# A slot without x moves from slot 32 to slot 4

## The diff under test

One number: the second slot without x is slot 4 and no longer slot 32. In slots 5 to 31 every third of x comes one slot later than before; slot 32 takes a third; from slot 33 on each slot has the third that it had.

```diff
         FIRST_ROUNDS = CB * BLOCK_ROUNDS
         SLOT_THIRD = THIRDS * FIRST_ROUNDS + 1
-        REST_SLOTS = (2, 32, 41)
+        REST_SLOTS = (2, 4, 41)
 
         def x_at(s):
             at = SLOT_THIRD + s - sum(rest <= s for rest in REST_SLOTS)
             return (at // THIRDS, at % THIRDS) if s not in REST_SLOTS else ((at + 1) // THIRDS, None)
```

## The computation

```python
mask = x.sum(-1) != 0                                # x: (512, 64, 768)
scores = where(mask, einsum('bld,d->bl', x, aw), -inf)
feature = einsum('bl,bld->bd', softmax(scores), x)   # (512, 768)
g_h = relu(einsum('bd,hdk->bhk', feature, gW1) + gb1)
gate = softmax(einsum('bhk,hke->bhe', g_h, gW2) + gb2)[arange(b), D]
h1 = relu((einsum('bd,edk->ebk', feature, eW1) + eb1) * inv1 + bn1_b)
h2 = relu((einsum('ebk,eko->ebo', h1, eW2) + eb2) * inv2 + bn2_b)
rep = einsum('be,ebo->bo', gate, h2)
out = softmax((einsum('bo,hoc->bhc', rep, hW) + hb)[arange(b), D])
```

## Baseline

| what | value |
|---|---|
| time, median of 3 runs | 577.0 us (576.61 to 577.19) |
| time of the profiled execution | 576.55 us |
| its span | 574.8 us |
| TensorE (PE) busy | 518.0 us, 90% |
| VectorE busy | 480.3 us, 84% |
| ScalarE busy | 459.4 us, 80% |
| moved by DMA | 167.61 MB, mean 292 GB/s |
| granted TensorE clock, mean | 0.948 |

### Profiler output for the unedited kernel

How to read it: one execution, slowest core, us unless ns; L and a number is a source line. 1 busy time by engine, 2 the same in 40 slices (tenths; PEclk the granted TensorE clock), 3 DMA queues, 4 the chain that set the end, 5 groups by cost and what they waited for, 6 DMA issues and landing times.

```text
span 574.8 us, 10788 instructions
## 1 busy us (share of the span) xinstructions
PE 518.0 (90%) x3978; PEld 406.5 (71%) x3978; DVE 480.3 (84%) x919; ACT 459.4 (80%) x959; POOL 88.3 (15%) x130
## 2 busy tenths in 40 slices
PE   2567767769999999999999999999999999999996
PEld 0111121336977787878888888889889989998996
DVE  8899999998999897979999999765477686668664
ACT  6889999997998998888999899645566666666662
POOL 4000000001213021211111211111212222222210
PEclk9966676898999999999999999999999999999998
DMA  8999999999999999999999974545545656575620
GB/s 336 381 401 401 401 400 402 401 391 399 405 390 394 387 389 389 390 395 393 377 324 392 382 260 120 173 125 171 167 146 178 208 167 202 165 211 163 197 90 0
DMA packets 51910, 167.61 MB, mean 292 GB/s; under 512 B 4629, under 2 KB 4741, under 8 KB 51858
## 3 DMA queue, kind: packets, MB, share of 16 engines
q1 hardware_dynamic: 35344, 100.68, 45.6%
q0 software_dynamic: 16512, 66.25, 34.3%
q10 hardware_dynamic: 2, 0.00, 0.0%
HBM read 166.91 MB, written 0.00 MB: 290 GB/s over the span
## 4 chain that ended last, share of the span: by engine, by line
PE 46%; ACT 3%; DVE 2%; issue 1%; ACTq 0%; DVEq 0%
PE banks L1001 9%; PE banks L991 8%; PE banks L992 8%; PE banks L993 8%; PE banks L1000 5%; PE banks L1099 3%; PE banks L998 2%; ACT copy_out L469 1%; PE banks L999 1%; ACT h L517 1%; DVE prod_out L712 1%; ACT whi L454 1%; PE banks L1169 1%; PE turn_ps L1134 0%; DVE wlo L700 0%
## 5 line engine op out<-in xcount | busy, mean ns | idle before, releaser
L712 DVE CUSTOM_DVE_ANT_0 prod_out<-xring,aw_bc 128x768 bf16<-128x768 f32 x256 | 233.5, 948 | 6.3 <-DMA xring<-in_r_x_dram 3.4
L469 ACT ACTIVATE copy_out<-xring 128x768 bf16<-128x768 f32 x256 | 212.7, 833 | 6.8 <-DMA xring<-in_r_x_dram 5.7
L700 DVE TENSOR_TENSOR wlo<-wraw,whi 128x1152 fp32r<-128x1152 f32 x106 | 142.7, 1352 | 31.0 <-ACT whi L454 30.8
L454 ACT ACTIVATE whi<-wraw 128x1152 fp32r<-128x1152 f32 x106 | 122.7, 1159 | 48.1 <-PE banks L993 27.3
L991 PE MATMUL banks<-feat,whi 128*128 128x256 f32 x441 | 127.5, 289 | 1.7 <-ACT w2raw L519 0.9
L993 PE MATMUL banks<-feat,wlo 128*128 128x256 f32 x441 | 124.7, 283 | 0.0
L992 PE MATMUL banks<-feat,whi 128*128 128x256 f32 x441 | 124.7, 283 | 0.0
L1099 PE MATMUL banks<-xring,pwin 128*32 128x385 f32 x992 | 112.1, 592 | 10.7 <-ACT pwin L487 10.6
L434 POOL DMA_DIRECT2D wraw<-in_L_rec_eW_dram x90 | 68.3, 759 | 245.7 <-DVE wlo L700 239.9
L991 PEld LDWEIGHTS banks<-feat,whi 128*128 128x128 f32 x441 | 84.4, 191 | 2.9 <-ACT w2raw L519 1.3
L992 PEld LDWEIGHTS banks<-feat,whi 128*128 128x128 f32 x441 | 84.5, 192 | 0.0
(11 more groups left out here) (138 smaller groups left out, 570.9 us busy)
## 6 DMA issues: line engine op xcount, KB each, us to landing
xring<-in_r_x_dram SPq DMA_DIRECT2D x128, 768.0 KB, 8.6
wraw<-in_L_rec_eW_dram POOLq DMA_DIRECT2D x90, 576.0 KB, 4.7
wraw<-in_L_rec_gW_dram POOLq DMA_DIRECT2D x16, 576.0 KB, 6.3
w2raw<-in_L_rec_eW_dram POOLq DMA_DIRECT2D x6, 576.0 KB, 7.8
w2raw<-in_L_rec_gW_dram POOLq DMA_DIRECT2D x1, 48.0 KB, 5.5
h<-in_L_rec_eb_dram POOLq DMA_DIRECT2D x1, 24.0 KB, 4.9
h<-in_L_rec_bn_g_dram POOLq DMA_DIRECT2D x1, 24.0 KB, 5.2
h<-in_L_rec_bn_b_dram POOLq DMA_DIRECT2D x1, 24.0 KB, 5.3
```

The costliest lines, as they stand in the source:

```text
L454: nc.scalar.activation(whi[:, split_slot(u), :, :], wraw[:, raw_slot(u), :, :], ACT.Copy).then_inc(hi_ready, 1)
L469: nc.scalar.activation(copy_out[:, t % 2, :], x_in[:, r % RING_ROUNDS, j, i, :], ACT.Copy, accum_out=rowsum[:, r % 2, t:t + 1]).then_inc(s ...
L700: nc.vector.tensor_tensor(wlo[:, split_slot(u), :, :], wraw[:, raw_slot(u), :, :], whi[:, split_slot(u), :, :].bitcast(F32), ALU.subtract) ...
L712: nc.vector.tensor_tensor_reduce(out=prod_out[:, t % 2, :], in0=x_in[:, r % RING_ROUNDS, j, i, :], in1=aw_bc[:, :], scale=1.0, scalar=0.0, ...
```

## On the chip

| kernel | median | runs |
|---|---|---|
| before | 576.67 us (576.40 to 578.22) | 13 |
| changed | 578.28 us (577.92 to 579.72) | 13 |

A forecast was written before the change was run, and what follows sets the result against it. It took TensorE to carry the time from the first slot, idling only where VectorE or ScalarE hands over late. 577.0 - 1.2 (early gain) + 1.8 (late loss) = 577.6 us, range 575.2 to 580.2 us.

The forecast's parts named there:

- That work is moved and not removed: Slot 4 onward: three tiles of x move later, costing VectorE about 2.85 us and ScalarE about 2.5 us.
- The early slots give back 1.2 us: Slots 1 to 6: TensorE loses 1.6 us in all; a slot without x there wins back about 1.2 us.
- the losses ahead of slot 4 stay: Slots before 4: TensorE's losses there remain, so about 1.2 us of the 1.6 us is won back.
- Of 2.85 us of new VectorE work late, 1.8 us are lost: Late slots, to the last x at about 350 us: TensorE loses 1.8 us of VectorE's added 2.85 us.
- the two slots by which weights are split ahead: Late slots: this lead of the split weights takes up the rest of 2.85 us beyond the 1.8 us lost.
- Slot 32 is where the engines catch up: Without slot 32's pause, VectorE and ScalarE carry 2.5 to 2.85 us more until slot 41 and on.
- the late term: Late slots: the loss counted against the early gain, 1.8 us.
- The rival: Split weights lead enough, early 1.6 us all kept: 575.4 us; chance 0.27 for faster by over 0.2%.

## Looking back

### Why the prediction was right in direction and short in size

The main cause of the measured slowdown: from slot 27 to slot 50 VectorE has no idle time, and the change puts work into that stretch that lay outside it before: the scores of 57 tiles in place of 55, and the mask of one more round. Its length went from 103.13 to 105.11 us, it starts 0.71 us earlier, and TensorE ends 1.27 us later. With the moved third's work left out on VectorE and ScalarE together, the kernel took 576.11 us beside 576.92 us for the kernel before, and TensorE stood 0.87 us ahead of it after the stretch; so the third's work is 1.27 + 0.87 = 2.14 us of loss.

- **That work is moved and not removed, from one stretch where VectorE and ScalarE are full into another.** Right. Both engines had the same prices per tile after the change (949 and 832 ns).
- **The early slots give back 1.2 us.** Right in kind, and near in size by luck. TensorE was 0.82 us ahead by slot 12 and 1.16 us at slot 32. With the pause put at slot 20 instead, it was 0.09 us ahead by slot 12, so slot 4 is what gives the first part. The forecast said that the losses ahead of slot 4 stay, but its 1.2 us is more than what is then left: of the 0.35, 0.41 and 0.86 us that it read, only the 0.86 us in slot 6 lies behind slot 4. And it took that one for gone. It went from 0.86 to 0.62 us only: ScalarE, freed of three tiles, ran into a weight load that hadn't landed and waited 1.19 us, so its next split came only some 1.6 us sooner, counted from slot 2. That is this row of the changed kernel's timeline of ScalarE:

```profile
160.83 1.17 ACT L454 ACTIVATE whi<-wraw 128x1152 fp32r<-128x1152 f32 x1 [1.19 <-DMA wraw<-in_L_rec_gW_dram]
```

  Another 0.50 us came in slot 8, where the busy time shows next to nothing. In two places there TensorE starts a matmul 0.36 us after the one before it, where 0.12 us is usual, each time just after ScalarE's read of a finished tile. In the kernel before:

```profile
174.44 0.28 PE L993 MATMUL banks<-feat,wlo 128*128 128x256 f32 x1
174.80 0.39 PE L991 MATMUL banks<-feat,whi 128*128 128x256 f32 x1
...
175.85 0.28 PE L993 MATMUL banks<-feat,wlo 128*128 128x256 f32 x1
176.21 0.39 PE L1143 MATMUL turn_ps<-h,gW_sb 128*8 128x256 f32 x2
```

  In the changed kernel these two distances are 0.12 and 0.21 us, which is 0.39 of the 0.50 us. The last 0.47 us came in slots 30 and 31; with the pause at slot 20 most of that came too (0.34 us), so it belongs to the moved thirds and not to slot 4.
- **Of 2.85 us of new VectorE work late, 1.8 us are lost, and the two slots by which weights are split ahead take up the rest.** The sum was mis-sized at both ends. VectorE's unbroken stretch grew by 1.98 us and not by 2.85: it begins in the middle of a slot's third, so two tiles are new in it and not three, and one tile starts every 0.88 us where the row of the group says 948 ns a tile; the mask of one more round is the rest. And nothing was taken up: TensorE lost 2.43 us from slot 32 to slot 51. It never waited for a split weight there. At the start of slot 40, in which it lost 1.15 us, the low part of that slot's weights had been ready for 1.10 us (2.61 us in the kernel before); what it waited for was ScalarE's read of a finished tile, and ScalarE had waited for VectorE's maximum. So the lead of the weights doesn't shield TensorE from an engine that is late with other work as well.
- **Slot 32 is where the engines catch up; without it they carry the new work on.** The second half is right and the first is wrong. VectorE shows no idle mark before slot 50 in either kernel, so no pause in its stretch leaves it time in which the new work could be absorbed. Its split of slot 35's weights starts 1.27 us later than before, counted from slot 2 (290.29 - 149.29 = 141.00 against 287.40 - 147.67 = 139.73 us). Every later split up to slot 50 ends 1.25 or 1.26 us late as well, and TensorE comes to that shift by and by. The two rows, of the kernel before and of the changed one:

```profile
287.40 1.35 DVE L700 TENSOR_TENSOR wlo<-wraw,whi 128x1152 fp32r<-128x1152 f32 x1
290.29 1.34 DVE L700 TENSOR_TENSOR wlo<-wraw,whi 128x1152 fp32r<-128x1152 f32 x1
```

  With the pause at 32 kept and the one at 41 given up (578.59 us), TensorE was still 0.63 us ahead at slot 36 and 1.57 us behind at slot 51, and VectorE's stretch was 105.27 us long. Which pause of the stretch is given up decides in which slots TensorE stalls, and changed its final shift by 0.3 us.
- **Which engine.** The prediction named both, without choosing. With ScalarE's part alone left out nothing came back (TensorE 1.34 us behind, 579.31 us); with VectorE's part alone 0.86 of 2.14 us did (577.28 us), since VectorE then waited 1.22 us for ScalarE's high part; with both all of it did. VectorE paces the stretch, and ScalarE has so little room that it is next in line.

So 0.6 us was forecast and about 1.4 us measured, above all because the late term was too small, 1.8 us where 2.43 us were lost; the gain before it came out near its size, but only in part for the reason given. The rival, in which TensorE feels nothing late and all of the early 1.6 us is kept, is refuted by the 2.43 us.

The Trainium skill, Perfetto Trace Analysis, section "Identifying the Most-Contended Engine", says that matmul busy share is not a good measure of how close TensorE is to its roofline, while for VectorE occupancy is a fair one. The trace here fits that: from 262 to 365 us of the changed kernel TensorE shows 100.60 of 103 us busy although it lost 2.43 us, and VectorE, busy for 102.28 us, sets the pace. How far either is from its roofline no run here shows.

### What to carry to other kernels

Before moving work between places, find for the engine that does it the stretch without any idle mark, from its last idle time to its next. Here work that moved into that stretch lengthened it by its full start-to-start time, and work moved within it made 0.3 us of difference. The engine named at a stall can be a messenger; follow it back to its own last idle time. Waits too short to be marked idle add up as well, so compare the starts of the same work in both traces. When two engines hand work back and forth, leaving work out on one alone can understate its price, so leave it out on both before calling a cause small.

### What the runs showed of the hardware that was not expected

Two of the seven profiled executions, the changed kernel's and that of the kernel with pauses at 2, 4 and 32, had a granted clock of 0.74 and 0.73 from 137 to 143 us (a mix of 2.4 and 1.2 GHz) where the others had 1.00. TensorE runs the same program up to there in all of them, matmuls that only keep it busy and those of the features; the last round's features took 4.49 instead of 2.79 us, and slot 2 started 1.63 and 1.66 us later than in the kernel before. In three of the other five the clock was 0.66 from 120 to 130 us, and in the kernel before 0.78 from 130 to 137 us, where TensorE is still waiting for x, and there slot 2 wasn't held up: a fall of the clock cost time only where TensorE had no wait to spend it in. Behind slot 2 the executions repeat each other closely: at slot 12 all the kernels with a pause at slot 4 lie within 0.17 us of each other.
